# Transposes moved between a pair's two groups, x requested one pair later, weights copied into each batch's own slot

## The chip, the cores and the metric

The kernel runs on one core of a Trainium2 chip. The metric is the device time of one execution in microseconds, the median of several runs. The engines are called as in the profile: PE multiplies, ACT and DVE copy and add, POOL fills constants, SP issues most transfers (DMA).

## What is computed

Each of 64 batches has 64 rows of x with 256 numbers. A category number per batch picks one of 64 weight matrices (256 x 256) and one bias row; the output is x + x W + b, all in float32.

```python
def reference(x, itok_B_0_63, L0_cond_W, L0_cond_b):
    ...
        selected_W = W[cat_ids]
        selected_b = b[cat_ids]
        out = jnp.einsum('bsd,bdh->bsh', x, selected_W) + selected_b[:, None, :]
        return out
    x = x + _L0_cond_ref(x, itok_B_0_63, L0_cond_W, L0_cond_b)
```

x is (64, 64, 256), W is (64, 256, 256), 256 KB a matrix. The category numbers are drawn at random from 0 to 63, so several batches share a matrix.

## The kernel before

**Tiling.** Four batches make a group, two groups a pair: 16 groups, 8 pairs. x lies in `x_sb` with 128 rows for a group in two halves j. For each pair PE makes 8 transposes of 128 x 128 into PSUM (`xt_ps`); ACT copies the result to `xt_sb` in one operation of 1024 columns. For each group PE multiplies 2 halves x 2 parts of the depth x 4 batches, 16 products of 256 columns that fill `out_ps`; a list of instructions counts 16, the trace 32 for a group, since each float32 product leaves two records. A bias matmul from `bias_parts` opens or closes a group's PSUM bank (6 banks in turn), and DVE adds x to the bank in `add_x`. The result stays in `x_sb` and SP stores it.

**Weights.** `w_sb` has a slot of 512 columns for each batch. SP loads the first eight matrices directly. For the others a matmul of 0/1 tables finds out whether the category stood in an earlier batch; then the load is skipped (its source address is made absent, the transfer is issued but moves nothing), and `slot_row` holds the slot of the first batch of that category. Before a group's products ACT copies batches 0 and 2 and DVE batches 1 and 3 of it from that slot into `w_ring`, a ring of three groups (`copy_weights`); so also for a batch whose own matrix was loaded. Each `copy_weights` reads two slot numbers from SBUF into registers (TENSOR_LOAD), waits until the ring entry is free (products three groups ago) and until the loads of its group have landed.

**Order.** Nothing reorders the instructions: each engine runs its own list as written, and semaphores tie them.
- SP: eight matrices, x of pair 2, then for every 8 batches the loads with x of the pair after the next behind the fourth; 16 matrices may be in flight; after all loads the stores, pair by pair as they are added, the last pair in three pieces.
- ACT: issues x of pair 0 and pair 1 and the bias table; copies the transposes of pairs 0 and 1; then for each pair the weights of the next two groups, then the transposes two pairs ahead (`xt_sb` has three entries).
- DVE: makes the tables, splits the bias into parts that bf16 can hold (`split_bias`, in two halves), then alternates `add_x(g)` and the weight copies of group g + 2.
- PE: per pair the two groups' products, then the transposes two pairs ahead; every second pair also four bias matmuls ahead of the products.

Of the kernel before, what the change touches and what calls it, by code (L numbers as in the profile page):

```python
# [5 lines left out]
def conditional_residual(nc, x, cat_ids, w, bias, out):  # L6
# [13 lines left out]
    W_RING = 3  # L20
    XT_RING = 3
# [16 lines left out]
    with ExitStack() as ctx:  # L38
# [10 lines left out]
        w_ring = sb("w_ring", [P, W_RING, G, E, H], f32)  # L49
# [6 lines left out]
        after = sb("after", [B, B], f32)  # L56
        not_before = sb("not_before", [B, B], f32)
# [35 lines left out]
        after_made = sem("after_made")  # L93
# [9 lines left out]
        not_before_made = sem("not_before_made")  # L103
# [40 lines left out]
        def matrix(g, b):  # L144
            if g < OWN:
                return w_sb[:, (g * G + b) * MATRIX:(g * G + b + 1) * MATRIX]
            return w_ring[:, g % W_RING, b].rearrange("p e h -> p (e h)")
# [52 lines left out]
        def _(act):  # L200
# [3 lines left out]
            load_x(act, 1)  # L204
# [11 lines left out]
            copy_transposes(1)  # L216
            for m in range(PAIRS):
                for g in (2 * m + 2, 2 * m + 3):
                    if g < GROUPS:
                        copy_weights(act, copy, 0, g)  # L220
                if m + 2 < PAIRS:
                    copy_transposes(m + 2)

        @block.gpsimd
        def _(pool):
# [4 lines left out]
            count(after[:], B, 1, -1).then_inc(after_made, 1)  # L230
# [8 lines left out]
        def _(dve):  # L239
            nc.vector.memset(counters[:], 0.0).then_inc(counters_step, 1)  # L240
            dve.wait_ge(after_made, 1)
            nc.vector.tensor_scalar(not_before[:], after[:], 0.0, None, ALU.is_ge).then_inc(not_before_made, 1)
# [6 lines left out]
            nc.vector.tensor_scalar(ident[:], off_diagonal[:], 0.0, None, ALU.is_equal).then_inc(ident_made, 1)  # L249
            dve.wait_ge(row_made, 1)  # L250
# [9 lines left out]
            dve.wait_ge(not_before_made, 1)  # L260
# [5 lines left out]
            nc.vector.scalar_tensor_tensor(out=same[:], in0=ids_all[0:B, :], scalar=ids_col[:, 0:1], in1=not_before[:],  # L266
# [41 lines left out]
            split_bias(0)  # L308
            for g in range(GROUPS):
                add_x(g)  # L310
                if g + 2 < GROUPS:
                    copy_weights(dve, nc.vector.tensor_copy, 1, g + 2)
                if g == 1:
                    split_bias(1)

        @block.tensor
        def _(pe):
# [12 lines left out]
            def own_bias(g, first):  # L330
                band, half, tile = g * G // BAND, g // TILES % HALVES, g % TILES
                rows = slice(tile * P // TILES, (tile + 1) * P // TILES)
                if g >= OUT_BANKS:
                    pe.wait_ge(added, g - OUT_BANKS + (2 if g == GROUPS - 1 else 1))
                own = own_rows[rows, half * G:(half + 1) * G, :]
                if g == GROUPS - 1:
                    for j in range(J):
                        nc.tensor.matmul(rows_ps(g, j), own, bias_parts[rows, band, :], start=True, stop=False, skip_group_check=True)
                    return None
                return nc.tensor.matmul(out_ps[g % OUT_BANKS][:], own,  # L340
# [3 lines left out]
            def products(g, bias_first):  # L344
# [7 lines left out]
                for j in range(J):  # L352
                    for e in range(E):
                        for b in range(G):
                            made = nc.tensor.matmul(rows_ps(g, j)[b * M:(b + 1) * M],  # L355
                                                    xt_sb[:, g // 2 % XT_RING, g % 2, j, e, b * M:(b + 1) * M],
                                                    matrix(g, b)[:, e * H:(e + 1) * H],
# [60 lines left out]
```

## Time and profile before

| | |
|---|---|
| time, median of 3 runs | 59.8 us (59.62 to 59.8) |
| the profiled execution | 60.16 us |
| its span, first to last instruction | 58.4 us |
| PE busy | 45.9 us, 79% |
| ACT busy, DVE busy | 25.4 us, 28.6 us |
| moved by DMA | 19.34 MB, mean 331 GB/s |

The page also cuts the span into 40 slices of 1.46 us each. A digit of PEclk is the granted TensorE clock in tenths of full speed. The chain of waits follows the work that ended last back to what released it; in it "issue" is time in which an engine waited for nothing that the profile shows, and ACTq is ACT's own queue of instructions. Times in the trace are counted from the span's start.

### The profile page before, as it was taken

The numbers are of one execution on the slowest core, as the hardware profiler recorded it, in microseconds if no ns is written. First come the engines' busy times: TensorE is split into PE (matmuls) and PEld (weight loads), VectorE is DVE, ScalarE is ACT, GpSimd is POOL, SyncE is SP. The second block draws the span as 40 slices with busy tenths as digits, with TensorE's granted clock in tenths as the row PEclk, the third lists the DMA queues.
The fourth block names the chain that finished last, engine by engine and source line by source line (L and its number), as shares of the span: only waits on it lengthen the run. The fifth ranks groups of instructions, "written<-read, shape, count | busy, mean of one in ns | idle before, by whom it ended". The sixth has DMA issues, their size and how long they took to land.

```text
span 58.4 us, 1758 instructions
## 1 busy us (share of the span) xinstructions
PE 45.9 (79%) x598; PEld 28.4 (49%) x598; DVE 28.6 (49%) x78; ACT 25.4 (43%) x37; POOL 1.2 (2%) x11
## 2 busy tenths in 40 slices
PE   0004999999989139999999999999999987699300
PEld 0004748454736026376566657557656636277000
DVE  2606828000471279681586385288341845766300
ACT  0080060700804089459349824993857625610000
POOL 5200000000000000000000000000000000000000
PEclk9999999999999995589999999999999999999999
DMA  0789999999999999999999999998899999627730
GB/s 0 187 234 319 368 380 401 404 392 389 382 396 380 389 387 385 389 386 386 387 400 373 390 387 387 390 389 289 327 393 399 404 397 394 237 94 286 259 107 4
DMA packets 10603, 19.34 MB, mean 331 GB/s; under 512 B 1058, under 2 KB 1378, under 8 KB 10594
## 3 DMA queue, kind: packets, MB, share of 16 engines
q1 hardware_dynamic: 9954, 18.11, 84.3%
q10 hardware_dynamic: 640, 1.11, 6.2%
q8 instruction: 5, 0.08, 0.6%
q14 instruction: 4, 0.03, 0.1%
HBM read 21.05 MB, written 4.19 MB: 432 GB/s over the span
## 4 chain that ended last, share of the span: by engine, by line
PE 47%; DMA 17%; SPq 14%; issue 7%; ACT 4%; ACTq 4%; DVE 1%
PE out_ps L355 36%; DMA w_sb<-in_L_cond_W 15%; SPq L170 10%; PE xt_ps L327 9%; ACTq L129 3%; SPq L129 2%; ACT w_ring L207 2%; DMA ids_row<-in_itok_B 2%; ACT xt_sb L207 2%; SPq L137 1%; PE out_ps L340 1%; DVE x_sb L306 1%; ACTq L207 0%; ACTq L158 0%
## 5 line engine op out<-in xcount | busy, mean ns | idle before, releaser
L355 PE MATMUL out_ps<-w_ring,xt_sb 128*32 128x256 f32 x448 | 27.3, 394 | 3.5 <-ACT w_ring L207 2.7
L207 ACT ACTIVATE w_ring<-w_sb 128x512 f32 x28 | 16.7, 625 | 15.9 <-DMA w_sb<-in_L_cond_W 10.5
L355 PEld LDWEIGHTS out_ps<-w_ring,xt_sb 128*32 128x32 f32 x448 | 15.3, 112 | 13.5 <-issue 6.4
L302 DVE TENSOR_TENSOR x_sb<-out_ps,x_sb 128x512 f32<-128x512 f32 x15 | 10.3, 689 | 11.9 <-PE out_ps L355 7.2
L160 DVE COPY w_ring<-w_sb 128x512 f32 x28 | 11.0, 425 | 8.8 <-DMA w_sb<-in_L_cond_W 3.5
L327 PE MATMUL xt_ps<-ident,x_sb 128*128 128x128 f32 x64 | 11.5, 334 | 0.1
L327 PEld LDWEIGHTS xt_ps<-ident,x_sb 128*128 128x128 f32 x64 | 9.6, 212 | 3.5 <-issue 3.4
L207 ACT ACTIVATE xt_sb<-xt_ps 128x1024 f32<-128x1024 f32 x8 | 8.1, 1018 | 7.1 <-PE xt_ps L327 5.4
L355 PE MATMUL out_ps<-w_sb,xt_sb 128*32 128x256 f32 x64 | 4.3, 428 | 0.0
L370 PE MATMUL out_ps<-same,counters 64*33 64x64 bf16 x1 | 0.2, 206 | 5.1 <-DVE same L266 5.1
L355 PEld LDWEIGHTS out_ps<-w_sb,xt_sb 128*32 128x32 f32 x64 | 2.1, 124 | 2.0 <-issue 1.2
L370 PEld LDWEIGHTS out_ps<-same,counters 64*33 64x33 bf16 x1 | 0.1, 104 | 5.1 <-issue 5.1
L207 ACT ACT_TABLE_LOAD x1 | 1.3, 1283 | 2.9 <-issue 2.9
L340 PE MATMUL out_ps<-bias_parts,own_rows 32*128 32x512 bf16 x15 | 2.0, 385 | 0.0
L365 PE MATMUL out_ps<-table,has_category 64*128 64x256 f32 x4 | 1.9, 570 | 0.0
L288 DVE CAST head<-out_ps 128x256 bf16<-128x256 f32 x2 | 0.8, 422 | 1.3 <-PE out_ps L365 1.3
L306 DVE TENSOR_TENSOR x_sb<-out_ps,x_sb 128x256 f32<-128x256 f32 x2 | 0.8, 424 | 0.6 <-PE out_ps L355 0.6
L263 DVE CUSTOM_DVE_ANT_0 ids_diagonal<-ids_all,ident 64x64 f32<-64x64 int32 x1 | 0.2, 217 | 1.8 <-DMA ids_all<-in_itok_B 1.8
L291 DVE SCALAR_TENSOR_TENSOR w_sb<-head,without_head,out_ps 128x256 f32<-128x256 bf16 x2 | 1.0, 481 | 0.2
L340 PEld LDWEIGHTS out_ps<-bias_parts,own_rows 32*128 32x128 bf16 x15 | 0.5, 91 | 1.1 <-issue 0.7
L365 PEld LDWEIGHTS out_ps<-table,has_category 64*128 64x128 f32 x4 | 0.8, 246 | 0.5 <-issue 0.3
L296 DVE SCALAR_TENSOR_TENSOR bias_parts<-head,without_both,w_sb 128x256 bf16<-128x256 bf16 x2 | 1.0, 486 | 0.1
(33 smaller groups left out, 7.2 us busy)
## 6 DMA issues: line engine op xcount, KB each, us to landing
w_sb<-in_L_cond_W SPq DMA_DIRECT2D x64, 256.0 KB, 7.2
out<-x_sb SPq DMA_DIRECT2D x7, 512.0 KB, 6.1
x_sb<-in_x SPq DMA_DIRECT2D x6, 512.0 KB, 8.4
x_sb<-in_x ACTq DMA_DIRECT2D x2, 256.0 KB, 2.8
x_sb<-in_x ACTq DMA_DIRECT2D x1, 512.0 KB, 5.2
out<-x_sb SPq DMA_DIRECT2D x1, 256.0 KB, 2.0
out<-x_sb SPq DMA_DIRECT2D x2, 128.0 KB, 2.4
table<-in_L_cond_b ACTq DMA_DIRECT2D x1, 64.0 KB, 3.6
```

What stands on the lines that cost most here:

```text
L129: return nc.values_load_multi_w_load_instructions(row, engines=[eng.engine], min_val=0, max_val=top, skip_runtime_bounds_check_because="ma ...
L160: copy(matrix(g, b), slot(slots[b // 2])).then_inc(w_copied[mine], 1)
L170: sp.dma_start(w_sb[:, n * MATRIX:(n + 1) * MATRIX], bass.AP(w.tensor, at, [[MATRIX, P], [1, MATRIX]]), **how).then_inc(w_loaded[n], 16)
L207: return nc.scalar.activation(dst, src, ACT.Copy)
L291: nc.vector.scalar_tensor_tensor(out=rest[:, n], in0=head[:, n], scalar=without_head[:, 0:1], in1=gather_ps[n], op0=ALU.mult, op1=ALU.add) ...
L296: nc.vector.scalar_tensor_tensor(out=bias_parts[:, n], in0=head[:, n], scalar=without_both[:, 0:1], in1=rest[:, n], op0=ALU.mult, op1=ALU. ...
L302: nc.vector.tensor_tensor(x_sb[:, g], out_ps[g % OUT_BANKS][:], x_sb[:, g], ALU.add).then_inc(added, 1)
L306: nc.vector.tensor_tensor(x_sb[:, g, j], rows_ps(g, j), x_sb[:, g, j], ALU.add).then_inc(added, 1)
L327: made = nc.tensor.transpose(xt_ps[:, half, j, e, :], x_sb[:, 2 * m + half, j, e::E], ident[:])
L340: return nc.tensor.matmul(out_ps[g % OUT_BANKS][:], own, bias_parts[rows, band, :].unsqueeze(1).to_broadcast([P // TILES, J, H]), start=fi ...
L355: made = nc.tensor.matmul(rows_ps(g, j)[b * M:(b + 1) * M], xt_sb[:, g // 2 % XT_RING, g % 2, j, e, b * M:(b + 1) * M], matrix(g, b)[:, e ...
L365: nc.tensor.matmul(gather_ps[n], has_category[:, n].rearrange("c t p f b -> c (t p f b)"), table[:], start=True, stop=True).then_inc(bias_ ...
```

## The change

The transposes of the next pair go between the two groups of a pair on PE, so `xt_sb` needs two entries. SP asks for x of the next pair rather than the one after it, and x of pair 1 goes from ACT's queue to SP's, behind the first four matrices. The ring goes: `place_weights` copies a batch's matrix into its own slot of `w_sb` (onto itself where it was loaded), and `products` reads the slots. Since a slot may now be read while another engine writes it, a batch may only take its matrix from an earlier group, and each engine waits until both have copied all groups before. Without a ring the copies may run ahead: from the ninth group on one group further. `may_serve` takes the place of `not_before` in the tables. Both halves of the bias are gathered and split at the start, and group 0's products precede pair 1's transposes.

```diff
-    W_RING = 3
-    XT_RING = 3
+    XT_RING = 2
+    LANDED = GROUPS // 2
...
-        def copy_weights(eng, copy, mine, g):
-            if g == OWN:
-                eng.wait_ge(slots_made, 1)
-                for n in range(DIRECT):
-                    eng.wait_ge(w_loaded[n], 16)
+        def matrix(n):
+            return w_sb[:, n * MATRIX:(n + 1) * MATRIX]
+
+        def place_weights(eng, copy, mine, g):
+
             if g == OWN:
                 eng.wait_ge(slots_made, 1)
                 for n in range(DIRECT):
                     eng.wait_ge(w_loaded[n], 16)
             slots = values(eng, slot_row[32:33, mine, 2 * g:2 * g + 2], (B - 1) * MATRIX)
-            if g >= OWN + W_RING:
-                eng.wait_ge(multiplied, g - W_RING + 1)
+            if g > OWN:
+                eng.wait_ge(w_copied[1 - mine], 2 * (g - OWN))
+                eng.wait_ge(w_copied[mine], 2 * (g - OWN))
             for b in range(G):
                 eng.wait_ge(w_loaded[g * G + b], 16)
                 if b % 2 == mine:
-                    copy(matrix(g, b), slot(slots[b // 2])).then_inc(w_copied[mine], 1)
+                    copy(matrix(g * G + b), slot(slots[b // 2])).then_inc(w_copied[mine], 1)
...
-            load_x(sp, 2)
+                if g == 0:
+                    load_x(sp, 1)
...
-                    if at == G - 1 and m + 2 < PAIRS:
-                        load_x(sp, m + 2)
+                    if at == G - 1 and m + 1 < PAIRS:
+                        load_x(sp, m + 1)
...
-            load_x(act, 1)
...
             copy_transposes(0)
-            copy_transposes(1)
-            for m in range(PAIRS):
-                for g in (2 * m + 2, 2 * m + 3):
-                    if g < GROUPS:
-                        copy_weights(act, copy, 0, g)
-                if m + 2 < PAIRS:
-                    copy_transposes(m + 2)
+            placed = OWN
+            for m in range(PAIRS - 1):
+                copy_transposes(m + 1)
+                until = 2 * m + (4 if 2 * m < LANDED else 5)
+                for g in range(placed, min(until, GROUPS)):
+                    place_weights(act, copy, 0, g)
+                placed = until
...
-            dve.wait_ge(after_made, 1)
-            nc.vector.tensor_scalar(not_before[:], after[:], 0.0, None, ALU.is_ge).then_inc(not_before_made, 1)
...
+            nc.vector.scalar_tensor_tensor(out=may_serve[:], in0=ahead[:].rearrange("p g b -> p (g b)"), scalar=1.0, in1=ident[0:B, 0:B],
+                                           op0=ALU.is_ge, op1=ALU.add).then_inc(may_serve_made, 1)
...
-            split_bias(0)
+            for n in range(BANDS):
+                split_bias(n)
+            placed = OWN
             for g in range(GROUPS):
                 add_x(g)
-                if g + 2 < GROUPS:
-                    copy_weights(dve, nc.vector.tensor_copy, 1, g + 2)
-                if g == 1:
-                    split_bias(1)
+                until = g + (3 if g < LANDED else 4)
+                for to_place in range(placed, min(until, GROUPS)):
+                    place_weights(dve, nc.vector.tensor_copy, 1, to_place)
+                placed = until
...
-            gather_bias(0)
+            for n in range(BANDS):
+                gather_bias(n)
+            products(0, False)
             transpose_pair(1)
-            for g in range(2):
-                products(g, False)
             pe.wait_ge(own_rows_made, 1)
-            pe.wait_ge(bias_split, 1)
-            for g in range(2):
-                own_bias(g, False).then_inc(multiplied, 1)
-            transpose_pair(2)
-            gather_bias(1)
+            pe.wait_ge(bias_split, BANDS)
+            own_bias(0, False).then_inc(multiplied, 1)
+            for g in range(1, TILES):
+                own_bias(g)
+            products(1)
             for m in range(1, PAIRS):
-                if m == 2:
-                    pe.wait_ge(bias_split, BANDS)
-                if m == 1:
-                    for g in (2, 3):
-                        own_bias(g, True)
-                elif m % 2 == 0:
-                    for g in range(2 * m, 2 * m + TILES):
-                        own_bias(g, True)
-                for g in (2 * m, 2 * m + 1):
-                    products(g, True)
-                if m + 2 < PAIRS:
-                    transpose_pair(m + 2)
+                products(2 * m)
+                if m + 1 < PAIRS:
+                    transpose_pair(m + 1)
+                if m % 2 == 1 and m + 1 < PAIRS:
+                    for g in range(2 * m + 2, 2 * m + 2 + TILES):
+                        own_bias(g)
+                if m == PAIRS - 2:
+                    last_bias(1)
+                products(2 * m + 1)
```

Three places of the instruction lists show what moves. On PE, the end of the program (pairs 6 and 7) before; x32 are the 32 products of a pair, x8 a pair's transposes, `bias_parts` the bias matmuls:

```order
L355 MATMUL out_ps<-w_ring,xt_sb 32x256 x32
L327 MATMUL xt_ps<-ident,x_sb 128x128 x8
L340 MATMUL out_ps<-bias_parts,own_rows 128x512 x3
L338 MATMUL out_ps<-bias_parts,own_rows 128x256 x2
L355 MATMUL out_ps<-w_ring,xt_sb 32x256 x64
```

and the same place now:

```order
L364 MATMUL out_ps<-w_sb,xt_sb 32x256 x32
L331 MATMUL xt_ps<-ident,x_sb 128x128 x8
L342 MATMUL out_ps<-bias_parts,own_rows 128x512 x3
L350 MATMUL out_ps<-bias_parts,own_rows 128x256
L364 MATMUL out_ps<-w_sb,xt_sb 32x256 x32
L331 MATMUL xt_ps<-ident,x_sb 128x128 x8
L350 MATMUL out_ps<-bias_parts,own_rows 128x256
L364 MATMUL out_ps<-w_sb,xt_sb 32x256 x48
```

Before, the last transposes stood ahead of both groups of pair 6; now they stand behind its first, and three groups (x48) follow them. On ACT, the end of its list before, from the copy of the last transposes on:

```order
L207 ACTIVATE xt_sb<-xt_ps 128x1024
L129 TENSOR_LOAD slot_row
L207 ISA
L207 ACTIVATE w_ring<-w_sb 128x512
L207 ISA
L207 ACTIVATE w_ring<-w_sb 128x512
L129 TENSOR_LOAD slot_row
L207 ISA
L207 ACTIVATE w_ring<-w_sb 128x512
L207 ISA
L207 ACTIVATE w_ring<-w_sb 128x512
```

and now, from the copies of group 14 on:

```order
L128 TENSOR_LOAD slot_row
L206 ISA
L206 ACTIVATE w_sb<-w_sb 128x512
L206 ISA
L206 ACTIVATE w_sb<-w_sb 128x512
L206 ACTIVATE xt_sb<-xt_ps 128x1024
L128 TENSOR_LOAD slot_row
L206 ISA
L206 ACTIVATE w_sb<-w_sb 128x512
L206 ISA
L206 ACTIVATE w_sb<-w_sb 128x512
```

Before, the copies of groups 14 and 15 both stood behind the last transposes; now only those of group 15. On SP, the first x that it asks for, before, behind the eighth matrix:

```order
L170 ISA
L170 DMA w_sb<-in_L_cond_W 128x512
L137 DMA x_sb<-in_x 128x2x512
L129 TENSOR_LOAD source_row
L170 REGISTER_ALU
L170 DMA w_sb<-in_L_cond_W 128x512
```

and now, behind the fourth:

```order
L169 ISA
L169 DMA w_sb<-in_L_cond_W 128x512
L136 DMA x_sb<-in_x 128x2x512
L128 TENSOR_LOAD ids_row
L169 ISA
L169 DMA w_sb<-in_L_cond_W 128x512
```

That x was pair 2's before and is pair 1's now; pair 2's follows behind the twelfth matrix, where pair 3's stood.

## Rows read from the trace of the kernel before

**Rows 1.** The page: span, granted clock and throughput in 40 slices of 1.46 us.

```profile
span 58.4 us, 1758 instructions
...
PEclk9999999999999995589999999999999999999999
...
GB/s 0 187 234 319 368 380 401 404 392 389 382 396 380 389 387 385 389 386 386 387 400 373 390 387 387 390 389 289 327 393 399 404 397 394 237 94 286 259 107 4
```

**Rows 2.** The chain of waits: start us, us, what.

```profile
11.75 8.78 DMA w_sb<-in_L_cond_W
...
20.69 0.64 ACT w_ring L207
...
21.42 3.23 PE out_ps L355 x32
...
26.05 0.33 PE out_ps L340 x4
26.38 3.59 PE out_ps L355 x64
29.97 1.16 PE xt_ps L327 x8
...
45.20 0.58 issue
45.78 1.02 ACT xt_sb L207
...
49.02 0.94 issue
...
50.86 3.69 PE out_ps L355 x64
...
54.58 0.42 DVE x_sb L306
```

**Rows 3.** Busy us by stretch: PE, PEld, DVE, ACT, POOL, clock, DMA share, GB/s.

```profile
19.20:21.40 2.20, 0.01 (x3) 0.01 (x1) 1.18 (x3) 0.71 (x2) 0.00 (x0) 1.00 1.05 387
21.40:24.65 3.25, 3.23 (x33) 1.67 (x33) 2.64 (x7) 2.50 (x4) 0.00 (x0) 0.58 1.05 388
45.98:50.86 4.88, 3.88 (x69) 2.26 (x66) 2.73 (x7) 2.72 (x5) 0.00 (x0) 1.00 0.97 364
```

**Rows 4.** Slot-number loads, whole span, then 41 to 50: ns min/median/max, first and last start.

```profile
L129 ACTq TENSOR_LOAD <-slot_row x14: 482/501/1948, 12.6 to 48.1; - x14
...
L129 ACTq TENSOR_LOAD <-slot_row x4: 508/1884/1948, 41.0 to 48.1; - x4
```

**Rows 5.** Timeline, early: start us, us, engine, line, operation, count, idle before.

```profile
8.41 0.42 DVE L288 CAST head<-out_ps 128x256 bf16<-128x256 f32 x1 [1.31 <-PE out_ps L365]
...
9.79 0.49 DVE L296 SCALAR_TENSOR_TENSOR bias_parts<-head,without_both,w_sb 128x256 bf16<-128x256 bf16 x1
...
10.31 4.30 PE L355 MATMUL out_ps<-w_sb,xt_sb 128*32 128x256 f32 x64
```

**Rows 6.** Timeline of ACT: a transpose copy and the two weight copies behind it.

```profile
41.03 1.02 ACT L207 ACTIVATE xt_sb<-xt_ps 128x1024 f32<-128x1024 f32 x1 [1.11 <-issue]
41.95 1.14 ACT L207 ACTIVATE w_ring<-w_sb 128x512 f32 x2
```

**Rows 7.** Issue and landing of pair 5's store and of the last store.

```profile
L191 SPq DMA_DIRECT2D out<-x_sb x1: 372/372/372, 46.5 to 46.5; - x1
...
DMA to landing us min/median/max: 6.7/6.7/6.7
...
L196 SPq DMA_DIRECT2D out<-x_sb x1: 333/333/333, 55.0 to 55.0; - x1
...
DMA to landing us min/median/max: 2.9/2.9/2.9
```

**Rows 8.** Instruction fetches by DMA, 17 to 18 and 50 to 52: share of 16 engines.

```profile
q8 instruction: 1, 0.02, 6.9%
...
q8 instruction: 1, 0.02, 2.9%
```

More of the change, by code:

```diff
@@ L48, in conditional_residual @@
         w_sb = sb("w_sb", [P, B * MATRIX], f32)
-        w_ring = sb("w_ring", [P, W_RING, G, E, H], f32)
         x_sb = sb("x_sb", [P, GROUPS, J, D], f32)
@@ L55, in conditional_residual @@
         ids_col = sb("ids_col", [B, 1], f32)
-        after = sb("after", [B, B], f32)
-        not_before = sb("not_before", [B, B], f32)
+        ahead = sb("ahead", [B, GROUPS, G], f32)
+        may_serve = sb("may_serve", [B, B], f32)
         same = sb("same", [B, B], bf16)
@@ L92, in conditional_residual @@
         table_loaded = sem("table_loaded")
-        after_made = sem("after_made")
+        ahead_made = sem("ahead_made")
         exponent_made = sem("exponent_made")
@@ L102, in conditional_residual @@
         counters_step = sem("counters_step")
-        not_before_made = sem("not_before_made")
+        may_serve_made = sem("may_serve_made")
         ident_made = sem("ident_made")
@@ L142, in rows_ps @@
             return out_ps[bank % OUT_BANKS][:, j]
[L144 to L147, printed above, removed]
-        def copy_weights(eng, copy, mine, g):
+        def matrix(n):
+            return w_sb[:, n * MATRIX:(n + 1) * MATRIX]
+        def place_weights(eng, copy, mine, g):
             if g == OWN:
@@ L228, in count @@
                                       allow_small_or_imprecise_dtypes=True)
-            count(after[:], B, 1, -1).then_inc(after_made, 1)
+            nc.gpsimd.iota(ahead[:], pattern=[[G, GROUPS], [0, G]], base=0, channel_multiplier=-1,
+                           allow_small_or_imprecise_dtypes=True).then_inc(ahead_made, 1)
             count(exponent[:], 1, 0, -2, TOP).then_inc(exponent_made, 1)
@@ L249, in _ @@
             nc.vector.tensor_scalar(ident[:], off_diagonal[:], 0.0, None, ALU.is_equal).then_inc(ident_made, 1)
+            dve.wait_ge(ahead_made, 1)
+            dve.wait_ge(ident_made, 1)
+            nc.vector.scalar_tensor_tensor(out=may_serve[:], in0=ahead[:].rearrange("p g b -> p (g b)"), scalar=1.0, in1=ident[0:B, 0:B],
+                                           op0=ALU.is_ge, op1=ALU.add).then_inc(may_serve_made, 1)
             dve.wait_ge(row_made, 1)
@@ L259, in _ @@
             nc.vector.tensor_copy(own_rows[:], batch_here[:].unsqueeze(2).to_broadcast([P, HALVES * G, M])).then_inc(own_rows_made, 1)
-            dve.wait_ge(not_before_made, 1)
+            dve.wait_ge(may_serve_made, 1)
             dve.wait_ge(ids_loaded, 16)
@@ L265, in _ @@
             dve.wait_ge(ids_col_made, 1)
-            nc.vector.scalar_tensor_tensor(out=same[:], in0=ids_all[0:B, :], scalar=ids_col[:, 0:1], in1=not_before[:],
+            nc.vector.scalar_tensor_tensor(out=same[:], in0=ids_all[0:B, :], scalar=ids_col[:, 0:1], in1=may_serve[:],
                                            op0=ALU.is_equal, op1=ALU.mult).then_inc(same_made, 1)
@@ L328, in transpose_pair, with own_bias @@
                     made.then_inc(transposed, 1)
-            def own_bias(g, first):
+            def own_bias(g, first=True):
                 band, half, tile = g * G // BAND, g // TILES % HALVES, g % TILES
@@ L333, in own_bias, with last_bias, products @@
                 if g >= OUT_BANKS:
-                    pe.wait_ge(added, g - OUT_BANKS + (2 if g == GROUPS - 1 else 1))
-                own = own_rows[rows, half * G:(half + 1) * G, :]
+                    pe.wait_ge(added, g - OUT_BANKS + 1)
                 if g == GROUPS - 1:
-                    for j in range(J):
-                        nc.tensor.matmul(rows_ps(g, j), own, bias_parts[rows, band, :], start=True, stop=False, skip_group_check=True)
+                    last_bias(0)
                     return None
-                return nc.tensor.matmul(out_ps[g % OUT_BANKS][:], own,
+                return nc.tensor.matmul(out_ps[g % OUT_BANKS][:], own_rows[rows, half * G:(half + 1) * G, :],
                                         bias_parts[rows, band, :].unsqueeze(1).to_broadcast([P // TILES, J, H]),
                                         start=first, stop=not first, skip_group_check=True)
-            def products(g, bias_first):
+            def last_bias(j):
+                band, half, tile = BANDS - 1, HALVES - 1, TILES - 1
+                rows = slice(tile * P // TILES, P)
+                pe.wait_ge(added, GROUPS - OUT_BANKS + j)
+                nc.tensor.matmul(rows_ps(GROUPS - 1, j), own_rows[rows, half * G:(half + 1) * G, :], bias_parts[rows, band, :],
+                                 start=True, stop=False, skip_group_check=True)
+            def products(g, bias_first=True):
                 pe.wait_ge(xt_ready, g // 2 + 1)
@@ L356, in products @@
                                                     xt_sb[:, g // 2 % XT_RING, g % 2, j, e, b * M:(b + 1) * M],
-                                                    matrix(g, b)[:, e * H:(e + 1) * H],
+                                                    matrix(g * G + b)[:, e * H:(e + 1) * H],
                                                     start=not bias_first and j == 0 and e == 0,
```

## Prediction

> **What bounds the kernel now.** I read the page first, then the chain of waits, then single stretches. The page [rows 1] shows loads at 380 to 400 GB/s from the eighth microsecond to about the 40th, a PE clock at about half in the middle, and a throughput that falls to 94 GB/s shortly before the end: so neither the transfers nor PE fill the whole span. The chain [rows 2] divides it into three parts. Up to 21.42 it is a load: w14 (the matrix of batch 14), the last that group 3 waits for, lands at 20.53, ACT copies it (0.64) and group 3's products start. From there to 45.20 nothing but PE stands in it: two groups are 3.59 (1.80 each), eight transposes 1.16, four bias matmuls 0.33. From 45.20 the chain leaves PE: 0.58 of issue, the 1.02 copy of the transposes, then slot-number loads on ACT (ACTq L129, issue) up to the last two groups at 50.86, which end at 54.55. PE is busy 3.88 of the 4.88 us from 45.98 [rows 3].
>
> Two costs hide in this. Group 3 takes 3.23 where 1.80 is usual: PE had idled 2.20 us before it, and the granted clock of that stretch is 0.58, for most of it the lower level, 1.2 GHz [rows 3]. And a slot-number load takes 0.50 on the median, but 1.88 and up to 1.95 among ACT's four that start from 41.0 on [rows 4], when the out stores read SBUF.
>
> **The start.** What is loaded does not change in amount: with these category numbers 41 of the 64 matrices are loaded by either rule, since whatever repeats within a group of four stands in an earlier group too (worked out from the reference's input). What changes is the order in SP's queue. Before, the x of pairs 0, 1 and 2 stood ahead of the first conditional matrix; now only pairs 0 and 1 do. One pair is 524 kB, at the 389 GB/s of these slices [rows 1] 1.35 us, by which every later matrix up to the last x lands earlier. w14: 20.53 - 1.35 = 19.2; with the copy (0.64) and the step to PE (0.1) group 3 starts at about 19.9 instead of 21.42: **-1.5**. Pair 1's x moves from ACT's queue to SP's, behind w0 to w3, and costs w4 to w7 one issue, about 0.45; pair 2's x no longer stands behind w7, so w8 is issued as before.
>
> Is PE there by 19.9? Groups 0 and 1 took 4.30 together, and the first half of the bias was split in 1.87, from 8.41 to 10.28 [rows 5]. Now the second gather follows the first at once (to about 9.2), and group 0 runs ahead of pair 1's transposes: at 2.15 (half of 4.30) to 3.23 (the slow group of [rows 3]) it ends at 11.4 to 12.4, the transposes at 12.6 to 13.6, the biases, for which both splits are done by 12.2, at 12.9 to 13.9, group 1 at 14.7 to 15.7, group 2 (its copies, 2.1 behind the transposes, are ready then) at 16.6 to 17.6, transposes and biases at 18.1 to 19.1. That leaves 0.8 to 1.8 us of cover; I take 1.3. The new DVE operation for may_serve takes the place of the one for not_before and lies in DVE's wait for the ids: nothing. The second split, now ahead of the first add, lies in the same cover. Without it each of these would cost its own length.
>
> **The middle.** PE's work from group 3's start to group 9's end does not change: seven groups x 1.80, three transposes x 1.2, biases 0.35. Before, group 3 cost 1.43 more. If the clock holds now, this would be another -1.4, but it isn't kept: between a pair's transposes and the next pair's first products stands ACT's chain, the 1.02 copy and two weight copies (1.14, overlapping a little), 2.1 after the transposes end [rows 6], 2.2 with the steps. PE has only the odd group to do meanwhile, 1.80 (2.13 where four biases stand there). So each pair waits 0.4 or 0.1, and group 4, whose xt copy queues behind group 3's weights on ACT, 0.4. Groups 4, 6 and 8 give about 1.0, and group 5 waits for its last load about as long as PE needs anyway. Group 9 ends at 19.9 + 12.6 + 3.6 + 0.35 + 1.1 = 37.6, against 39.79: **-2.2**. The new wait on the other engine's copies stops ACT or DVE, and behind it the next xt copy (ACT) and the next add (DVE); the other engine is then one group ahead at most, and I cost it at nothing, because both copy sets lie within the same group time. Bounds: 0 and, if ACT always came last by one DVE set, 0.76 in each of four pairs, 3.0. I take the near end because DVE has no transposes to copy.
>
> **The end.** From group 9 on the work is six groups (10.8), two transposes (2.4), biases 0.35: 13.55. Before it took 54.55 - 39.79 = 14.76, so 1.2 of waits: those in [rows 2] from 45.20 on. They go: the transposes of pair 7 now precede group 13, and groups 10 to 14 are copied up to one group sooner, so that a 1.95 slot load lies beside 3.6 of products. Left is 0.45 for group 10 (after transposes 5). Late next is group 15's copy on ACT: copy of the transposes, slot load from about 46.6, 1.95, two copies 1.14, ready at 49.9, needed at about 49.9: just hidden. PE ends at 37.6 + 13.55 + 0.45 = 51.6: **-2.9** so far, and the last add at 52.1 instead of 55.0.
>
> In a sentence apart: the Trainium skill (DMA: Bandwidth & Descriptors, Latency and other measured facts) gives such a register load a floor of about 600 ns; the rows agree before the stores (0.50) and have more than three times that during them, and by the page's figure the waits removed here wouldn't have been there and the end would give 0.7 us less.
>
> **What the stores give back.** Bytes don't change, and the stores wait behind all loads in SP's queue. The store of pair 5, issued at 46.5, lands at 53.2; the last one, issued at 55.0, at 57.9, and the span ends 0.5 behind [rows 7]. Behind it the traffic falls to 94 GB/s [rows 1], because pair 6 is not yet added. Now pair 6 and the last pair are added in time to queue straight behind pair 5: 53.2 + 1.35 + 1.35 = 55.9 landed, + 0.5 = 56.4. By the chain alone it would be 52.1 + 0.35 issue + 2.0 to 2.9 to landing + 0.5 = 55.0 to 55.9. The queue is later: of the 2.9 won on PE it gives back about 0.8. One engine's share of it is an instruction fetch, 2.9% of 16 engines over 2 us, so 0.9 us on one of them [rows 8]; should it fall elsewhere, the queue is done at 55.5. **Sum:** 58.4 - 2.1 = 56.3 for the span. The profiled execution took 60.16, 1.76 more than its span, and the median of the runs is 59.8; I take the difference off the median: **57.7**.
>
> **Rivals.**
> The queue doesn't hold (fast side): fetches fall elsewhere and the chain sets the end, at 55.0 to 55.9, so -2.5 to -3.4. If moreover the fetch between 17 and 18, 6.9% of 16 engines over 1 us and so 1.1 us of one engine [rows 8], misses the loads of group 3, all from there on comes up to 1.1 sooner, and with the near end of the landing it is -3.9 at most, since DMA then has no idle left. 55.9 to 57.3, nearest 56.9. For it: around 52 the queue had next to nothing to do [rows 1]. Against it: pair 5's store took 6.7 to land [rows 7].
> The clock falls once more before group 3: PE idles about 1.3 there instead of 2.20. Group 3 then takes 3.23 again, about 0.9 of the 1.4 reaches the end (the rest lies in group 4's wait), and the last add comes at 53.0, the landing at 55.9: chain and queue about together, with 0.3 to 0.5 for both: 58.2.
> The clock falls again and again (slower): the change splits PE's run of two groups and a transpose into pieces with a wait of 0.4 in each pair. If four of those waits (groups 4, 6, 8, 10) brought the clock down for one group each, 4 x 1.43 = 5.7 come on top of -2.9: 62.6. From two such falls on, the gain of 2.1 is gone. Against it: from 45.98 to 50.86 PE waited 1.0 in all, in two pieces, and the granted clock stayed at 1.00 [rows 3].
> [...]
> It doesn't do what it says (no change): if the loads land no earlier and ACT's chain costs 0.76 per pair more, the middle loses what the end wins: 59.8.
>
> **How the numbers follow.** Forecast 0.52 (57.3 to 58.0), fast side 0.20, clock once 0.12 (58.0 to 59.0), no change 0.06, slower 0.10. The measurement can tell some 0.3%, 0.2 us, from no change. Faster: 0.52 + 0.20 + 0.12 = 0.84; same 0.06; slower 0.10. The range runs from 56.2, which leaves out the far end of the fast side (0.04), to 59.2, which leaves out no change and slower (0.16): 0.20 outside in all. Of the unknown costs, the near half of the 3.0 us of waits between ACT and DVE lies within; more of it is the case of no change.
>
> **What the next profile should show.** Group 3's products starting near 19.9, at a granted clock near 1.00 in that stretch; waits of PE of about 0.4 ahead of groups 4, 6, 8 and 10 and none ahead of 12 to 15; group 9 ending near 37.6 and PE near 51.6; no gap in the store traffic before the last landing, at about 55.9. It would be wrong if PE waited on weight copies in the last four groups (slot loads), if the clock stood at half in more than one stretch, if ACT and DVE waited for one another, or if the last landing came later than 57.

## The result and the profile after

The changed kernel takes 57.51 us (median of 4 runs, 56.87 to 57.72) against 59.71 for the kernel before, beside it: a ratio of 0.963, 95% interval 0.954 to 0.973, so 2.2 us faster. In a later comparison the ratio was 0.970 (0.962 to 0.978). All ratios here leave out executions more than 1.5 per cent above the fastest of their kernel, while the medians count every one, so a ratio can differ from that of the medians beside it. The profiled execution took 57.52 with a span of 55.7, against 60.16 and 58.4.

The page of the changed kernel, span, granted clock and throughput, to be held against [rows 1]:

```profile
span 55.7 us, 1775 instructions
...
PEclk9999999999999999999999999999999999999999
...
GB/s 0 150 286 275 389 261 368 392 409 400 390 387 390 383 398 380 375 389 387 387 387 384 390 378 389 383 389 387 387 375 387 397 396 395 390 381 361 330 175 40
```

No slice of PEclk is below 9 any more; the dip of the throughput behind 39 us and the one to 94 GB/s before the end are gone; DMA now runs at 360 or more from the ninth microsecond to the 51st. A new dip to 261 stands at the start.

The end of its chain of waits (start us, us, what), the counterpart of [rows 2]:

```profile
27.54 8.30 DMA w_sb<-in_L_cond_W
36.03 0.44 DVE w_sb L159
36.46 0.14 issue
36.60 3.66 PE out_ps L364 x64
40.26 1.16 PE xt_ps L331 x8
...
41.67 3.66 PE out_ps L364 x64
...
46.70 5.36 PE out_ps L364 x96
52.08 0.42 DVE x_sb L308
```

A load still stands in it, but now it ends at 35.84, with w39 for group 9, not at 20.53. From 36.60 to the last add nothing but PE is in the chain: no copy of transposes and no slot load, as there was from 45.20 on before. Ahead of that load the chain is SP's issuing, from the first matrix on.

PE's products in the timeline (start us, us, ..., idle before and its releaser):

```profile
9.17 3.36 PE L364 MATMUL out_ps<-w_sb,xt_sb 128*32 128x256 f32 x32
...
16.34 1.93 PE L364 MATMUL out_ps<-w_sb,xt_sb 128*32 128x256 f32 x32 [0.47 <-DVE w_sb L159]
...
19.68 3.92 PE L364 MATMUL out_ps<-w_sb,xt_sb 128*32 128x256 f32 x64
...
25.54 3.97 PE L364 MATMUL out_ps<-w_sb,xt_sb 128*32 128x256 f32 x64 [0.78 <-DVE w_sb L159]
...
30.96 3.88 PE L364 MATMUL out_ps<-w_sb,xt_sb 128*32 128x256 f32 x64
...
36.60 3.66 PE L364 MATMUL out_ps<-w_sb,xt_sb 128*32 128x256 f32 x64 [0.60 <-DVE w_sb L159]
```

The first row is group 0, the second group 2. Each of the other rows is an odd group with the even one behind it: groups 3 and 4, 5 and 6, 7 and 8, 9 and 10. Two groups without a gap take 3.66, so 3.92, 3.97 and 3.88 hold waits of 0.26, 0.31 and 0.22 ahead of groups 4, 6 and 8. The larger waits stand in brackets: 0.47 ahead of group 2, 0.78 ahead of group 5 and 0.60 ahead of group 9.

The loads of w14, the last that group 3 needs, and of w23, the last that group 5 needs: issue (ns min/median/max, start us), then us from issue to landing, so about 18.2 and 24.8 (20.5 and 25.9 before):

```profile
L169 SPq DMA_DIRECT2D w_sb<-in_L_cond_W x1: 333/333/333, 11.7 to 11.7; - x1
...
DMA to landing us min/median/max: 6.5/6.5/6.5
...
L169 SPq DMA_DIRECT2D w_sb<-in_L_cond_W x1: 333/333/333, 17.5 to 17.5; - x1
...
DMA to landing us min/median/max: 7.3/7.3/7.3
```

### The profile page after: what moved, and what is told of

Read it like the earlier page. It is cut to its first block, busy times and chain, and to the rows that moved or that the text cites. A ratio compares the mean times of both kernels' runs of the same rounds, so it can differ in the third digit from the quotient of the medians.

```text
span 55.7 us, 1775 instructions
## 1 busy us (share of the span) xinstructions
PE 44.9 (81%) x598; PEld 27.9 (50%) x598; DVE 28.5 (51%) x78; ACT 25.5 (46%) x37; POOL 1.3 (2%) x11
## 4 chain that ended last, share of the span: by engine, by line
SPq 37%; PE 28%; DMA 17%; issue 10%; DVE 2%; DVEq 0%
SPq L169 27%; PE out_ps L364 23%; DMA w_sb<-in_L_cond_W 15%; SPq L128 6%; PE xt_ps L331 4%; SPq L136 4%; DMA ids_row<-in_itok_B 2%; DVE w_sb L159 1%; DVE x_sb L308 1%; PE out_ps L342 0%; PE out_ps L350 0%; DVEq L159 0%; DVEq L157 0%
## 5 line engine op out<-in xcount | busy, mean ns | idle before, releaser
L364 PE MATMUL out_ps<-w_sb,xt_sb 128*32 128x256 f32 x512 | 31.5, 394 | 2.0 <-DVE w_sb L159 1.8
L364 PEld LDWEIGHTS out_ps<-w_sb,xt_sb 128*32 128x32 f32 x512 | 17.4, 113 | 14.3 <-issue 7.2
L206 ACT ACTIVATE w_sb<-w_sb 128x512 f32 x28 | 16.5, 624 | 9.7 <-DMA w_sb<-in_L_cond_W 7.8
L159 DVE COPY w_sb<-w_sb 128x512 f32 x28 | 11.3, 425 | 11.4 <-DMA w_sb<-in_L_cond_W 5.3
L206 ACT ACTIVATE xt_sb<-xt_ps 128x1024 f32<-128x1024 f32 x8 | 8.2, 1026 | 11.7 <-PE xt_ps L331 10.1
L331 PE MATMUL xt_ps<-ident,x_sb 128*128 128x128 f32 x64 | 10.5, 312 | 0.0
L331 PEld LDWEIGHTS xt_ps<-ident,x_sb 128*128 128x128 f32 x64 | 8.8, 210 | 3.1 <-issue 3.0
L282 DVE TENSOR_SCALAR has_category<-ids_all,category 64x32 f32<-64x32 int32 x6 | 1.0, 226 | 0.0
L296 DVE CAST head<-w_sb 128x256 bf16<-128x256 f32 x2 | 0.6, 294 | 0.1
```

Source lines behind the costliest of these rows:

```text
L159: copy(matrix(g * G + b), slot(slots[b // 2])).then_inc(w_copied[mine], 1)
L206: return nc.scalar.activation(dst, src, ACT.Copy)
L282: nc.vector.tensor_scalar(has_category[:, n, :, part], ids, category[:, 0:1], None, ALU.is_equal).then_inc(has_category_made, 1)
L331: made = nc.tensor.transpose(xt_ps[:, half, j, e, :], x_sb[:, 2 * m + half, j, e::E], ident[:])
L364: made = nc.tensor.matmul(rows_ps(g, j)[b * M:(b + 1) * M], xt_sb[:, g // 2 % XT_RING, g % 2, j, e, b * M:(b + 1) * M], matrix(g * G + b)[ ...
```

## Experiments

The change has three parts that could carry the gain: the order (transposes between the groups, x one pair later, bias first), the own slots, and the lead of one group that the copies have from the ninth group on. Ratios below are to the kernel before, taken in the same comparison, with 95% intervals.

**The slots alone, in the old order.**

```diff
-            if g >= OWN + W_RING:
-                eng.wait_ge(multiplied, g - W_RING + 1)
+            if g > OWN:
+                eng.wait_ge(w_copied[1 - mine], 2 * (g - OWN))
+                eng.wait_ge(w_copied[mine], 2 * (g - OWN))
...
-                    copy(matrix(g, b), slot(slots[b // 2])).then_inc(w_copied[mine], 1)
+                    copy(matrix(g * G + b), slot(slots[b // 2])).then_inc(w_copied[mine], 1)
```

> The kernel before with one part of the change: own slots instead of the ring (and may_serve with the waits on the other engine's copies); transposes, x order, bias and copy order stay as before. Theory (the gain is in the order of PE and of the loads, the ring never held anything that counted): within 0.4 us of before, 59.3 to 60.0; group 12 to 15 still wait 0.5 each for late slot loads. Rival (the ring's wait for the products three groups ago was what held the copies): 1 us or more below before, under 58.7.

Measured 59.09 against 59.02, ratio 0.994 (0.990 to 0.999). The wait at the end is still there (PE's timeline, group 3 and then groups 14 and 15):

```profile
20.17 1.93 PE L355 MATMUL out_ps<-w_sb,xt_sb 128*32 128x256 f32 x32 [0.62 <-ACT w_sb L204]
...
50.63 3.66 PE L355 MATMUL out_ps<-w_sb,xt_sb 128*32 128x256 f32 x64 [1.00 <-DVE w_sb L157]
```

The theory held (its 59.3 to 60.0 counted from a kernel before at 59.7): without the lead, slots in place of the ring are worth little, about half a per cent (0.1 to 1.0).

**The new order without slots and without the lead, and the new order with slots and without the lead.** The first puts the ring of three groups back; both have

```diff
-                until = 2 * m + (4 if 2 * m < LANDED else 5)
+                until = 2 * m + 4
...
-                until = g + (3 if g < LANDED else 4)
+                until = g + 3
```

> The changed kernel with the ring of three groups back (its wait on the products three groups ago instead of the waits on the other engine's copies) and no copies that run ahead; transposes between the groups, x one pair later, bias at the start as in the change. Theory: within 0.4 us of the changed kernel, 57.1 to 57.9, since PE waits for loads in groups 5 and 9 and hardly for copies. Rival (the slots and their running ahead remove the waits at the end): the four last groups wait for slot loads of 1.2 to 1.9 us and it ends 1 us later, 58.5 or more.

> The changed kernel, own slots kept, but no copies that run one group ahead from the ninth group on. Theory (the waits at the end return, because the slot loads of the last groups stand behind the adds and take 1.2 to 1.9 us while the stores run): as order_only, PE waits 0.8 to 1.0 ahead of groups 11 or 12, 13 and 14, ends near 54.5 to 55.1, time 1.2 to 1.8 above the changed kernel. Rival (it was the ring's wait, not the missing lead): within 0.4 of the changed kernel.

Measured: with the ring 58.94 against 59.02, ratio 0.990 (0.982 to 0.997); with slots 58.41 against 59.31, 0.986 (0.981 to 0.991). The changed kernel beside the second had 57.77 and 0.970 (0.962 to 0.978); the intervals of these two don't meet. In the medians the second is 0.6 above the changed kernel, about half of the 1.2 to 1.8 that the theory had and more than the rival's 0.4. PE's timeline of the one with slots (an execution of 59.28), group 12 and then groups 14 and 15:

```profile
45.02 2.19 PE L364 MATMUL out_ps<-w_sb,xt_sb 128*32 128x256 f32 x32 [0.99 <-issue]
...
51.21 3.66 PE L364 MATMUL out_ps<-w_sb,xt_sb 128*32 128x256 f32 x64 [0.76 <-issue]
```

The waits at the end, 0.99 and 0.76, are back as soon as the lead is gone, whatever holds the weights. (My theory for the run with the ring had been that it keeps the gain; the rival named there won.)

**The changed kernel again, and a ring of four with the lead.** The second has a ring of four groups, and one of the tables lies in a part of it that is free at the start.

```diff
+    W_RING = 4
...
-        off_diagonal = sb("off_diagonal", [P, P], f32)
+        off_diagonal = w_ring[:, 3, 3, 1, 0:P]
...
+            if g >= OWN + W_RING:
+                eng.wait_ge(multiplied, g - W_RING + 1)
```

> The changed kernel itself, beside the others of this call. All theories: 0.963 of the kernel before by the first comparison (interval 0.954 to 0.973), so some 2 us below before on the same chip; PE starts group 3 at 19.7 and ends at 52.0.

> The changed kernel with a ring of four groups in place of the own slots (waiting for the products four groups ago; the table of column differences lies in a part of the ring that is free at the start, since four entries do not fit otherwise) and with the copies running ahead as in the change. Theory (the lead is what counts, the slots only make room for it): within 0.4 of the changed kernel, PE end at 51.8 to 52.4. Rival (the copies into own slots are worth something by themselves): 1 us above it.

Measured 57.77 and 57.79, ratios 0.970 (0.962 to 0.978) and 0.969 (0.958 to 0.979): the same. The slots make room for the lead and have no other worth that this pair can tell. In its second trace, of an execution of 58.58, the changed kernel's PE started group 3 at 20.40 rather than 19.7 and ended near 53.1, a microsecond later than in the first; the waits ahead of groups 5 and 9 were 0.94 and 0.76:

```profile
26.42 3.96 PE L364 MATMUL out_ps<-w_sb,xt_sb 128*32 128x256 f32 x64 [0.94 <-DVE w_sb L159]
...
37.64 3.66 PE L364 MATMUL out_ps<-w_sb,xt_sb 128*32 128x256 f32 x64 [0.76 <-DVE w_sb L159]
```

So a shift of a microsecond between two traces is not yet a difference between two kernels.

**The lead in the old order.** Own slots, transposes two pairs ahead, x and bias as before, and

```diff
-                for g in (2 * m + 2, 2 * m + 3):
-                    if g < GROUPS:
-                        copy_weights(act, copy, 0, g)
+                until = 2 * m + (4 if 2 * m < LANDED else 5)
+                for g in range(placed, min(until, GROUPS)):
+                    copy_weights(act, copy, 0, g)
+                placed = until
```

and the same on DVE.

> The kernel before with own slots and with the copies running one group ahead from the ninth group on, as in the change; transposes two pairs ahead, x order and bias as before. Theory (both the place of the transposes and the lead are needed: with the old order ACT copies the last transposes only behind group 11 and the slot loads come behind that): waits ahead of groups 12 to 14 shrink but about 0.5 to 1.0 stays, time 0.4 to 1.0 below before. Rival (the lead alone does it): PE runs through from group 10 on and the time is 1.5 to 2.0 below before, as the changed kernel.

Measured 57.73 against 59.35, ratio 0.975 (0.970 to 0.981). The rival won, nearly in full. PE's timeline, group 3 and then groups 12 to 15:

```profile
21.36 3.48 PE L361 MATMUL out_ps<-w_sb,xt_sb 128*32 128x256 f32 x32 [2.21 <-ACT w_sb L205]
...
45.92 7.11 PE L361 MATMUL out_ps<-w_sb,xt_sb 128*32 128x256 f32 x128
```

The start is that of the kernel before, with the wait of 2.21 and the slow group 3 behind it; but the last four groups run through in 7.11 from 45.92, where the kernel before needed from 45.98 to 54.55. So of the two reasons that the prediction gave for the end in one breath, the lead is the one that acts, and the place of the transposes isn't needed for it.

The results as a table, ratios to the kernel before:

| | no lead | lead |
|---|---|---|
| old order | 1 (ring), 0.994 (slots) | 0.975 (slots) |
| new order | 0.990 (ring), 0.986 (slots) | 0.963 and 0.970 (slots), 0.969 (ring of four) |

The lead is worth 1.6 to 2.3 per cent in either row, the order 0.5 to 1.2 and hardly more than its uncertainty. The order is itself a sum of parts, and the next experiments show that these pull against one another.

**The order of the loads.** The changed kernel with x asked for two pairs ahead:

```diff
+            load_x(act, 1)
...
-                if g == 0:
-                    load_x(sp, 1)
+            load_x(sp, 2)
...
-                    if at == G - 1 and m + 1 < PAIRS:
-                        load_x(sp, m + 1)
+                    if at == G - 1 and m + 2 < PAIRS:
+                        load_x(sp, m + 2)
```

> The changed kernel with x asked for two pairs ahead as before (pair 1 from ACT, pair 2 behind the eighth matrix). Theory (loads bound groups 5 and 9: 0.78 and 0.60 of wait there): the matrices land 1.35 later by the order, and 0.65 sooner since pair 1's x fills the slow start again, so group 5 starts at about 26.2 instead of 25.5, group 9 at 37.3 instead of 36.6, and the time is 58.0 to 58.4. Rival (the order of the loads is hidden, only the place of the transposes counts): 57.2 to 57.7, with group 9 at 36.6.

Measured 58.68, above the 58.0 to 58.4 of the theory, ratio 0.992 (0.988 to 0.997), on the chip where the kernel before had 59.02. PE's timeline, groups 5, 9 and the last three:

```profile
26.32 3.97 PE L364 MATMUL out_ps<-w_sb,xt_sb 128*32 128x256 f32 x64 [1.11 <-DVE w_sb L159]
...
37.16 3.92 PE L364 MATMUL out_ps<-w_sb,xt_sb 128*32 128x256 f32 x64 [0.26 <-DVE w_sb L159]
...
47.45 5.39 PE L364 MATMUL out_ps<-w_sb,xt_sb 128*32 128x256 f32 x96
```

Group 5 starts 0.78 and group 9 0.56 later than in the changed kernel's first trace, and the last three groups 0.82 later, close to the 0.7 that was expected; but the second trace of the changed kernel has both later still (26.42 and 37.64), so these rows don't show the cause. The ratio does show that x one pair later matters inside the new order: 0.992 against 0.963 and 0.970, and the intervals don't meet. That it does so by putting matrices ahead of x that isn't needed yet is the theory, not shown.

This kernel has the lead, too, and yet it is slower than the old order with the lead (0.975, 0.970 to 0.981). So with x asked for as before, the new place of the transposes and the early bias cost some 1.7 per cent, and x one pair later wins that back and a little more; what costs it, no run separates. The ratio has two causes of its own, since pair 1's x also went back to ACT: with that alone (next experiment) it is 0.982.

**Pair 1's x from ACT.** Three kernels tried to fill the dip to 261 GB/s. First at the start, as before:

```diff
+            load_x(act, 1)
...
-                if g == 0:
-                    load_x(sp, 1)
```

> The changed kernel with pair 1's x asked for by ACT at the start as before, all else as in the change. Theory (DMA moves only 261 GB/s around the eighth microsecond, because that x stands behind four matrices and SP issues 0.5 us a transfer; some 250 kB, 0.65 us, are lost and all later loads come that much late): the throughput there rises to 370, the last matrix lands near 43.9 instead of 44.5, groups 5 and 9 start 0.6 sooner (24.9 and 36.0), the time is 56.7 to 57.1. Rival (PE's own start is delayed, since x competes with the first four matrices: group 0 starts at 9.7 instead of 9.2): 57.4 to 57.9.

Then with a wait ahead of it, so that it doesn't overtake the first matrices:

```diff
+            act.wait_ge(x_head_loaded[1], 16)
+            load_x(act, 1)
```

> The changed kernel with pair 1's x asked for by ACT once pair 0's x has landed (about 4.2), so behind the first matrices but not in SP's queue. Theory (250 kB are lost around the eighth microsecond, because SP's queue is the only one that feeds DMA there): throughput there 360 or more instead of 261, group 0 starts at 9.2 to 9.4 as in the change, w23 and w39 land 0.4 to 0.6 sooner, the waits ahead of groups 5 and 9 fall from 0.78 and 0.60 to about 0.3 and 0, time 0.3 to 0.6 below the changed kernel. Rival (the first matrices share the transfers with x and land late, as when ACT asked at the start): group 0 starts at 9.7 or later and the time is 0.3 or more above it.

Measured 58.40 (ratio 0.982, 0.974 to 0.990) and 59.25 beside 59.31, too scattered for a verdict (57.3 to 59.9). In both traces (executions of 58.86 and 59.38) PE's start is late, as the rivals said; the first time lies even above its rival's 57.4 to 57.9. PE's timeline of the first, group 0 and then pair 1's transposes:

```profile
10.06 3.64 PE L363 MATMUL out_ps<-w_sb,xt_sb 128*32 128x256 f32 x32 [0.70 <-DMA w_sb<-in_L_cond_W]
13.64 1.98 PE L330 MATMUL xt_ps<-ident,x_sb 128*128 128x128 f32 x8
```

and of the second, group 0:

```profile
10.73 3.64 PE L364 MATMUL out_ps<-w_sb,xt_sb 128*32 128x256 f32 x32 [1.66 <-DMA w_sb<-in_L_cond_W]
```

The first four matrices come later, PE starts group 0 at 10.1 and 10.7 instead of 9.2 (9.5 in the changed kernel's second trace), and the transposes take 1.98 and 1.74 instead of 1.22. A third kernel gave PE other work meanwhile: x from ACT at the start, and

```diff
-            products(0, False)
             transpose_pair(1)
+            products(0, False)
```

> The changed kernel with pair 1's x asked for by ACT at the start (as in x1_from_act) and pair 1's transposes ahead of group 0's products again, so that PE has work until the first four matrices land near 9.9. Theory (loads are 0.65 sooner and PE is no longer held up by them): group 3 starts at 19.2 to 20.0, waits ahead of groups 5 and 9 fall below 0.3, PE ends at 51.2 to 51.8, time 0.4 to 0.8 below the changed kernel. Rival (what is won in the loads is lost at the start or at the end of the stores): within 0.3 of the changed kernel.

Measured 57.75, ratio 0.967 (0.957 to 0.977): as the changed kernel, so the rival again. The throughput in the slice of the dip rises from 261 to 370, but group 5 has to wait all the same, and only group 9's wait falls below the 0.3 of the theory (PE's timeline):

```profile
25.47 3.96 PE L363 MATMUL out_ps<-w_sb,xt_sb 128*32 128x256 f32 x64 [0.97 <-DVE w_sb L159]
...
36.29 3.94 PE L363 MATMUL out_ps<-w_sb,xt_sb 128*32 128x256 f32 x64 [0.23 <-DVE w_sb L159]
```

My theory of 250 kB lost held in part for the loads and not for the time. The last matrix landed at 43.97, 43.87 and 44.12 in these three kernels, w39 at 35.35, 35.24 and 35.52, against 44.46 and 35.84 in the changed kernel (45.41 and 36.88 in its second trace): sooner by 0.3 to 0.6 than in the first, where the theory had 0.65. In the first two PE, late from its start, didn't wait for a load ahead of groups 5 and 9 any more. In the third, what that slice won was partly lost in earlier ones (2.49 MB in the first seven slices, 2.41 in the changed kernel, 0.2 us at 389 GB/s), and w23, issued at 17.1 here and 17.5 in the changed kernel, lands at 24.7 in one and 24.8 in the other. No version beat the changed kernel clearly.

**The stores.** The changed kernel without the stores of pairs 0 to 3:

```diff
-            for m in range(PAIRS - 1):
+            for m in range(4, PAIRS - 1):
                 sp.wait_ge(added, 2 * m + 2)
```

> The changed kernel without the stores of pairs 0 to 3 (left out: half of the output is not written), 2.1 MB less to move. Queue theory (the stores queue behind one another and hold the end back): the last store lands 1.8 to 2.0 behind its issue instead of 2.7, from the last add to the end of the span 2.4 to 2.6 instead of 3.2; slot loads beside the last groups at 0.5 instead of 1.2. Rival (the chain sets the end): 3.1 to 3.3 from the last add to the end as now.

One execution, 57.85. DMA is idle in two slices ahead of the last stores, and still the last store takes 2.7, and the span (56.1) ends 3.2 behind the last add, as in the changed kernel (throughput by slice; then DVE's last add and the last store):

```profile
GB/s 0 159 276 283 346 238 377 400 403 399 387 387 387 389 383 384 383 389 383 390 384 387 392 371 386 390 383 390 396 362 384 177 169 222 0 0 332 285 102 41
```

```profile
52.47 0.42 DVE L308 TENSOR_TENSOR x_sb<-out_ps,x_sb 128x256 f32<-128x256 f32 x1 [0.44 <-PE out_ps L364]
```

```profile
L196 SPq DMA_DIRECT2D out<-x_sb x1: 985/985/985, 52.9 to 52.9; - x1
...
DMA to landing us min/median/max: 2.7/2.7/2.7
```

The queue of the earlier stores doesn't hold the end; the chain does. What the 2.7 is made of (a megabyte is issued between 49.7 and 52.9, and an instruction fetch falls there) wasn't separated. ACT's slot loads from 41 to 50 in the changed kernel:

```profile
L128 ACTq TENSOR_LOAD <-slot_row x3: 1171/1192/1399, 41.5 to 46.6; - x3
```

and in this one:

```profile
L128 ACTq TENSOR_LOAD <-slot_row x3: 490/498/912, 41.9 to 47.0; - x3
```

Most of their slowness goes with the stores. DVE's three loads there still had a median of 0.98 (1.20 in the changed kernel), beside the stores that are left.

**The kernel before, a second trace.**

> The kernel before, for a second trace. Theory (the half clock of group 3 in the first trace is one execution's, and what it cost there is partly taken back later by waits for loads): group 3 at full clock, starting at 20.2 to 21.4, group 9 ends 0.5 to 1.4 sooner than 39.8, the waits of some 0.3 to 1.0 ahead of groups 13 and 14 are there again, span 57.2 to 57.8. Rival (the fall of the clock belongs to the order before): clock at half again behind group 3, span 58.2 to 58.6.

One execution, 60.13 with a span of 58.4 again. PE's timeline, group 3 and the last two groups:

```profile
22.06 3.32 PE L355 MATMUL out_ps<-w_ring,xt_sb 128*32 128x256 f32 x32 [2.67 <-ACT w_ring L207]
...
51.51 3.66 PE L355 MATMUL out_ps<-w_ring,xt_sb 128*32 128x256 f32 x64 [1.38 <-DVE w_ring L160]
```

The clock fell again behind group 3's wait, and the wait at the end was larger still. It fell in the old order with the lead, too, behind 2.21 of idle, and not in the trace of the old order with slots, where PE had waited 0.62. In the changed kernel, whose PE doesn't wait there, no slice of either trace shows a fall. So this trace is the rival's. But the two traced executions of the kernel before, at about 60.1, are not typical: both have a mean granted clock of 0.971. Of the 51 executions of this kernel that were timed beside the experiments only 6 lie at 0.96 to 0.97 (59.4 to 60.4 us); the other 45 lie at 0.99 to 1.00, and the medians of 59.0 to 59.4 are mostly theirs. Of the old order with the lead only the traced execution of six shows the fall. So the ratios of these comparisons are hardly owed to the clock; for the first comparison (59.71) the clocks of the kernel before are not on record.

## Why the prediction was right, point by point

- **Total.** 57.7 forecast, 57.51 measured. The span moved by 2.7, not 2.1; the median by 2.2, because the profiled execution of before lay 0.45 above its median and that of the changed kernel on it.
- **The start, -1.5.** Group 3 started at 19.68 (19.9 forecast), but not because its load landed at 19.2: w14 landed at 18.2, and PE was the last, through its own work, with no cover left. My 1.3 us of cover was PE work that I had put too early and a load that came a microsecond sooner than I had said. PE came 0.6 behind the late end of my count (19.1): group 0 took 3.36, more than the 3.23 that I allowed at most, and 0.47 went by ahead of group 2 for DVE's copy, which I had called ready. The load's extra microsecond goes with an instruction fetch that no longer fell among group 3's loads (last section).
- **The clock.** No fall, as the forecast had it; the two rivals with a fall didn't happen. The row is no help for the first group: it reads 9 also where group 0's products took 3.36 instead of 1.93.
- **The middle, -2.2 at group 9's end.** It was mis-sized: group 9 ended at 38.4 (36.60 and half of 3.66), 1.4 ahead of before. The waits for ACT's chain were as forecast (0.26, 0.31 and 0.22 ahead of groups 4, 6 and 8, 0.8 in all; I had about 1.0). The step that failed is "group 5 waits for its last load about as long as PE needs anyway", and that none was given to group 9: these waits are 0.78 and 0.60. Behind it stands the 1.35 by which every later matrix was to land earlier: it was 2.3 for w14, 1.1 for w23 and 0.8 for w39, and the last matrix landed 0.6 later than before (44.5 against 43.8), about 0.4 of it because DMA had moved 0.17 MB less in the first 10.2 us (an estimate from the slices of both pages). Taking the waits between ACT and DVE as nothing was nearly right: DVE waited for ACT's copies 3.8 us in four pieces, yet the copies that PE stood still for ahead of groups 5 and 9 had themselves waited for a load that had just landed (24.8 and 35.8).
- **The end.** 14.0 forecast from group 9's end to PE's, 13.6 measured (38.4 to 52.06). The slot loads are hidden, and group 10 waits for nothing, because group 9 had waited. What hides them is the lead; that the transposes' place would do it was the wrong half of the reason.
- **What the stores give back, 0.8.** This step was wrong: nothing was given back. From the last add to the end it is 3.2 (3.4 before [rows 2]). I had added two pairs' transfer time behind pair 5's store; in fact the queue was short by then, pair 6's store landed at 53.0, and the chain, which I had priced at 55.0 to 55.9 and set aside, is what ended the span at 55.7.
- So the span's sum was off by -0.6: +0.8 in the middle, -0.4 at the end of PE, -1.0 behind it. That the time came out within 0.2 owes half a microsecond to the two profiled executions standing differently to their medians.
- **The rivals.** The fast one named the mechanism of the end rightly (the chain sets it). The one in which the change brings nothing had the right place, ACT and DVE waiting for one another, and the wrong price.

## What to carry to other kernels

When a chain leaves the busy engine only near the end, look for a small step that has grown there, here a register load that the stores slow to two to four times its length, and start it one stage sooner; that, with the slots that make room for it, gave two thirds or more of this gain, without the new order. A throughput that rises in one slice need not bring a given load home sooner: add up the bytes of all slices up to it, and take landing times transfer by transfer. Of parts of a change that seem to be worth one per cent together, ask for each alone: one may cost what another brings. And where a forecast has a chain and a queue for the end, find which of the two holds before adding: a kernel with half of the stores left out answers it.

## What the runs showed of the hardware

A register load of ACT from SBUF (two slot numbers) took 0.48 to 0.50 while only loads ran, less than the 600 ns that the prediction quotes as a floor, 1.17 to 1.40 beside the stores in the changed kernel and 1.88 on the median in the one before [rows 4]; with 2.1 MB fewer stores its median was 0.50 again.

An instruction fetch of 16 KB takes one DMA engine 1.1 us, and around it the loads land later. Between 20 and 21 in the changed kernel:

```profile
q8 instruction: 1, 0.02, 6.9%
```

There w20, behind x of pair 3, landed 1.7 after it, where 0.67 is usual; before, the fetch fell between 17 and 18 [rows 8] and the jump was between w12 and w13, in group 3's loads. In 13 of the 14 traces the largest delay of this kind from 13 us on, 1.0 to 1.6 us beyond the usual step, stands at the first such fetch, which started at any time from 17.0 to 22.4; in the other trace it was 0.4. Behind the later fetches it was 0.4 at most. So the link is shown by place and size in many traces; no kernel without the fetch was tried, and why the later ones cost so little stays open.

It is the likeliest reason why group 5 now waits where group 3 did, and part of why the clock fell. In the three traces with a fall (the kernel before twice, the old order with the lead) the fetch started at 17.0 to 17.3, w14 landed at 20.5 to 21.2, and PE waited 2.20 to 2.67 ahead of group 3. With slots alone in the old order it started at 21.3, w14 landed at 19.3, and PE waited 0.62 and kept its clock.
